# Attention stage on normed rows with joined weight matrices, router logits from extra columns, and part 1 routed in one chain

**Profiler page.** The page is one execution under the profiler, slowest core; times in us unless marked ns, Lnnn a source line. Parts: engine busy times, 40 slices in busy tenths (PEclk is TensorE's granted clock), DMA queues, the critical chain, the costliest instruction groups (busy, mean ns, idle before and its releaser), DMA issues.

```text
span 1483.2 us, 29794 instructions
## 1 busy us (share of the span) xinstructions
PE 1374.4 (93%) x7892; PEld 1175.1 (79%) x7893; DVE 772.2 (52%) x2094; ACT 572.3 (39%) x1224; POOL 646.9 (44%) x792
## 2 busy tenths in 40 slices
PE   6999888459997999999999999999899999999996
PEld 5888777348887888888888888888787787787775
DVE  2656664564443344444445444444666666666664
ACT  4877666222322232323322233233443343343441
POOL 2443146746777762541330234100464664554522
PEclk9999988569999899999999999999999999999998
DMA  8365344435666654764443343210343343343312
GB/s 268 118 213 158 95 151 165 154 113 186 203 210 210 218 190 142 217 186 134 139 125 99 105 141 96 81 55 27 73 114 84 104 117 81 99 120 78 99 46 57
DMA packets 152302, 195.37 MB, mean 132 GB/s; under 512 B 31681, under 2 KB 124993, under 8 KB 152257
## 3 DMA queue, kind: packets, MB, share of 16 engines
q0 software_dynamic: 42496, 102.79, 23.4%
q1 hardware_dynamic: 109760, 92.05, 20.3%
HBM read 130.30 MB, written 64.49 MB: 131 GB/s over the span
## 4 chain that ended last, share of the span: by engine, by line
PE 58%; POOL 3%; DVE 2%; issue 2%; ACT 2%; DMA 0%; DVEq 0%; ACTq 0%; POOLq 0%
PE bank L1165 31%; PE bank L1252 10%; PE bank L1290 6%; PE bank L1238 5%; PE bank L1189 3%; POOL work L726 2%; PE bank L1157 2%; PE bank L1262 1%; ACT xg L963 1%; ACT work L810 1%; DVE work L1675 1%; POOL rstd L564 0%; DMA w_hi<-in_w 0%; DVE work L1606 0%; POOL w_lo L621 0%
## 5 line engine op out<-in xcount | busy, mean ns | idle before, releaser
L918 ACT ACTIVATE hsT_hi<-bank 128x512 fp32r<-128x512 f32 x142 | 84.9, 598 | 398.4 <-PE bank L1189 398.4
L1631 DVE TENSOR_TENSOR work<-bank,work 128x512 f32<-128x512 f32 x142 | 98.2, 692 | 197.0 <-ACT work L913 98.3
L1165 PE MATMUL bank<-w_hi,xsT_hi 128*128 x568 | 190.7, 417 | 0.0
L1252 PE MATMUL bank<-gw_sb,work 128*128 128x256 f32 x768 | 180.4, 385 | 0.9 <-ACT work L958 0.9
L1165 PE MATMUL bank<-w_lo,xsT_hi 128*128 x568 | 179.4, 398 | 0.0
L1165 PE MATMUL bank<-w_hi,xsT_lo 128*128 x568 | 176.8, 393 | 0.0
L810 ACT ACTIVATE work<-work,shift,rstd 128x256 f32<-128x256 f32 x192 | 99.3, 589 | 169.8 <-POOL shift L568 169.8
L1252 PEld LDWEIGHTS bank<-gw_sb,work 128*128 128x128 f32 x768 | 141.0, 190 | 19.1 <-ACT work L958 1.1
L1624 DVE TENSOR_TENSOR hsT_lo<-bank,hsT_hi 128x512 fp32r<-128x512 f32 x142 | 98.2, 692 | 102.6 <-ACT hsT_hi L918 102.6
L592 POOL DMA_INDIRECT xs_dram<-xg,slot_now x128 | 126.3, 987 | 51.4 <-issue 33.0
L717 POOL DMA_INDIRECT work<-ys_dram,slot_now x128 | 125.8, 983 | 47.7 <-issue 34.1
(11 more groups left out here) (155 smaller groups left out, 2609.2 us busy)
## 6 DMA issues: line engine op xcount, KB each, us to landing
work<-in_w POOLq DMA_DIRECT2D x48, 512.0 KB, 6.0
w_hi<-in_w POOLq DMA_DIRECT2D x48, 512.0 KB, 6.3
work<-xs_dram SPq DMA_DIRECT2D x142, 128.0 KB
ys_dram<-work SPq DMA_DIRECT2D x142, 128.0 KB
work<-in_x SPq DMA_DIRECT2D x16, 512.0 KB, 3.9
x_dram<-work SPq DMA_DIRECT2D x16, 512.0 KB, 3.1
n_dram<-work SPq DMA_DIRECT2D x16, 512.0 KB, 3.2
xg<-n_dram POOLq DMA_DIRECT2D x16, 512.0 KB, 4.5
```

The source lines that it names most:

```text
L918: act.activation(hsT_hi[:, i.slot], bank[0][:, :], ACT.Copy).then_inc(hsT_hi_ready, 1)
L1165: mm = pe.matmul(to, a[:, k * P:(k + 1) * P], w[:, ds(w_columns + k * n, n)], start=(a is hi and w is w_hi and k == 0), stop=(a is lo and ...
L1252: mm = pe.matmul(bank[2 + pair][:, j * D:(j + 1) * D], hT[:, 2 * pair + j, k], gw_sb[:, layer, k], start=(k == 0), stop=(k == KD - 1))
L1631: dve.tensor_tensor(h_sb[:, i.slot], bank[4 + i.slot][:, :], g_sb[:, i.slot], ALU.mult).then_inc(h_done, 1)
```

**Starting point.**

| what | value |
|---|---|
| time, median of three (lowest to highest) | 1481.44 us (1481.18 to 1481.64) |
| span of the profiled execution | 1483.2 us |
| busy PE / DVE / ACT / POOL | 1374.4 / 772.2 / 572.3 / 646.9 us |
| stage A on PE ends; stage F's first expert matmul | 263.5 us; 313.96 us |
| one item of stage F on PE at full clock | 4.85 us |
| PE waits on POOL for expert weights, 345 to 800 us | 11.7 us in 2 waits, the longest 9.2 us |

**Reference program.**

```python
def _L0_gnn_ref(X, adj, mask, Wqk, Wv):       # X is layernorm(x)
    q, k = jnp.split(X @ Wqk, 2, axis=-1)
    v = X @ Wv
    agg = jnp.einsum('bij,bjd->bid', adj, k * mask[:, :, None])
    w = inv_scale * mask * jnp.einsum('bid,bid->bi', q, agg)
    return jax.nn.softmax(w, axis=1)[:, :, None] * v
...
x = x + _L0_gnn_ref(_layernorm(x), adj, nodemask, Wqk, Wv)        # attention: stage A
x = x + _L0_ffn_ref(_layernorm(x), wg, bg, w1, w3, w2)            # 8 experts, top 2: stage F
x = x + _L1_gnn_ref(_layernorm(x), adj, W1, b1, W2, b2, W3, b3)   # stage C
x = x + _L1_ffn_ref(_layernorm(x), Wg, bg, We, be)                # 16 experts by graph
```

**Change tried.** The transposes of the normed rows become the stationary operand. One pass of 512 moving columns gives both the query-key product `z` (with the joined matrix Wq Wk^T) and `v`. The adjacency then multiplies `z` directly, one matmul of 256 columns per tile. 16 further columns, from the gate matrix and from Wv times the gate matrix, give the router's logits without a transpose of the second norm; VectorE puts them together. Residual rows stay in a ring of seven groups, and both results are written in place. Part 0 becomes five groups (47 items), part 1 eleven (95 items), routed in one chain after the last group and ahead of stage F. GpSimd scatters part 0 from group 9; SyncE fills the expert rows of part 0 with zeros instead of eight padding scatters. Behind it GpSimd's order is: prepare expert 2, then two groups of scatters ahead of each of experts 3 to 7.

```diff
-FG = 6
+FG = 5
+XS = 7
...
-        EARLY, CONSTS = 3, 10
-        SCATTER_FROM = 12
-        SCATTER_TILES = ((0,), (1, 2), (3,))
-        ROWS_BEFORE_LOAD = (3, 2, 1, 2, 1)
-
-        EARLY_T = PART_T[1] - 2 * GT
-        ROUTE_TURNS = ((0, 0, PART_T[0]), (PART_T0[1], 0, EARLY_T), (PART_T0[1] + EARLY_T, EARLY_T, 2 * GT))
-        ROUTE_STEPS = (8, 9, 10, 11)
+        EARLY, CONSTS = 1, 10
+        SCATTER_FROM = 9
+        UNITS = 3
+        GROUPS_BEFORE_LOAD = (0, 2, 2, 2, 2, 2)
+        ROUTE_AT = 6
...
+            def zero_rows(part, first, tiles):
+                sp.dma_start(xs_dram[part][first * P:(first + tiles) * P, :].rearrange("(i p) n -> p i n", p=P),
+                             zero[:, :].unsqueeze(1).to_broadcast([P, tiles, D])).then_inc(rows_zeroed, 16)
...
+                if 3 <= g and ZERO_AT * (g - 3) < FI:
+                    zero_rows(0, ZERO_AT * (g - 3), min(ZERO_AT, FI - ZERO_AT * (g - 3)))
...
+            for g in range(GROUPS):
+                if g + 2 < GROUPS:
+                    rsqrt_x(g + 2)
+                if 1 <= g <= 6:
+                    split((g - 1) // 3, (g - 1) // 3, (g - 1) % 3)
+                if g in (0, 3):
+                    load_raw(g // 3)
+                    load_hi(g // 3, g // 3)
+                if g == 6:
+                    load_raw(2)
+                if g == SCATTER_FROM - 1:
+                    load_for_scatter(0)
+                    load_for_scatter(1)
+                if g == SCATTER_FROM:
+                    pool.wait_ge(routed, 1)
+                    pool.wait_ge(rows_zeroed, 16 * (1 + -(-FI // ZERO_AT)))
+                if g >= SCATTER_FROM:
+                    for u in range(UNITS - 1):
+                        scatter(unit // GT, unit % GT, 0)
+                        unit += 1
+                if g >= 1:
+                    rsqrt_x1(g - 1)
+                if g >= SCATTER_FROM and unit < GT * FG:
+                    scatter(unit // GT, unit % GT, 0)
+                    unit += 1
+            assert unit == GT * FG
+            rsqrt_x1(GROUPS - 1)
+
+            q = FG
+            for e, groups in zip(range(2, E0), GROUPS_BEFORE_LOAD):
+                for _ in range(groups):
+                    for j in range(GT):
+                        scatter(q, j, 1)
+                    q += 1
+                prepare(e, e, e % 2)
+                if e == 2:
+                    pool.wait_ge(routed, 2)
+            for q in range(q, GROUPS):
+                for j in range(GT):
+                    scatter(q, j, 1)
             pad(1)
-            prepare(E0 - 1, E0 - 1, 1)
...
+            for g in range(GROUPS):
+                copy_zv(GT * g)
+                copy_xnT(2 * g + 1)
+                if g + 1 < GROUPS:
+                    norm_x(g + 1, 0)
+                copy_zv(GT * g + 1)
+                if g >= 1:
+                    exp_w(g - 1)
+                if g == ROUTE_AT:
+                    route_exp_of(0, 0)
+                elif g == ROUTE_AT + 1:
+                    route_exp_of(0, 2)
+                copy_zv(GT * g + 2)
+                if g + 1 < GROUPS:
+                    copy_xnT(2 * g + 2)
+                    norm_x(g + 1, 1)
+                if g == ROUTE_AT:
+                    route_exp_of(0, 1)
+                copy_zv(GT * g + 3)
+                if g >= 2:
+                    norm_x1(g - 2)
 
 
...
-            def adj_and_transposes(g, j):
-
-                t = g.n * GT + j
...
-                wait(pe, tt_ready, t)
-                for k in range(KD):
-                    pe.matmul(bank[0][:, k * P:(k + 1) * P], xn[:, g.slot, j, k * P:(k + 1) * P],
-                              adj_sb[:, g.slot, j], start=True, stop=True)
-                for k in range(KD):
...
-                wait(pe, w_dot, t - 1)
-                wait(pe, v_ready, t - 1)
-                for k in range(KD):
-                    pe.matmul(bank[2 + j % 2][:, 0:D], tt[:, j, 0, k], mp[:, k], start=(k == 0), stop=(k == KD - 1))
-                for k in range(KD):
-                    mm = pe.matmul(bank[4 + j % 2][:, 0:D], tt[:, j, 1, k], wv_sb[:, k],
-                                   start=(k == 0), stop=(k == KD - 1))
-                mm.then_inc(uv_mm, 1)
...
+            def z_and_v(t):
+                pe.wait_ge(xnT_ready, t // 2 + 1)
+                wait(pe, v_ready, t - 2)
+                for k in range(KD):
+                    mm = pe.matmul(bank[2 + t % 3][:, :], xnT[:, t % GT, k], zvw[:, k, 0:2 * D],
+                                   start=(k == 0), stop=(k == KD - 1))
+                mm.then_inc(zv_mm, 1)
+
+            def gate_and_adj(t):
+
+                wait(pe, w_dot, t - 1)
+                wait(pe, xv_read, t // 2)
+                for k in range(KD):
+                    pe.matmul(bank56[:, t % 2, D:D + 2 * E0], xnT[:, t % GT, k], zvw[:, k, 2 * D:2 * D + 2 * E0],
+                              start=(k == 0), stop=(k == KD - 1))
+                g = t // GT
+                pe.wait_ge(z_ready, t + 1)
+                pe.wait_ge(adj_in[g % 2], 32 * (g // 2 + 1))
+                pe.matmul(bank56[:, t % 2, 0:D], adj_sb[:, g % 2, t % GT], z_sb[:, t % GT], start=True, stop=True
+                          ).then_inc(agg_mm, 1)
+
...
+
+            for i in range(2 * GROUPS):
+                g = i // 2
+                z_and_v(2 * i)
+                if i + 1 < 2 * GROUPS:
+                    xn_transposes(i + 1)
+                if i >= 1:
+                    gate_and_adj(2 * i - 1)
+                if i % 2 and g >= 1:
+                    p_to_columns(g - 1)
+                z_and_v(2 * i + 1)
+                if i % 2 == 0 and g >= 1:
+                    w_to_rows(g - 1)
+                gate_and_adj(2 * i)
+                if i == 2 * (ROUTE_AT + 1) + 1:
+                    pe.wait_ge(consts_in, 16 * CONSTS)
+                    route_counts(0)
+                if i == 2 * (ROUTE_AT + 2):
+                    route_ranks(0)
+            gate_and_adj(2 * i + 1)
             pe.wait_ge(routed, 1)
             pe.sem_inc(y_mm, 1)
+            pe.wait_ge(v_ready, TILES)
...
+            w_to_rows(GROUPS - 1)
+            p_to_columns(GROUPS - 1)
+            route_counts(1)
+            route_ranks(1)
             straight(0, 1, stage_f(True, False, False))
...
+            def dot_w(t):
+
+                dve.wait_ge(agg_mm, t + 1)
+                u = bank56[:, t % 2, 0:D]
+                dve.tensor_tensor_reduce(u, u, xn[:, t // GT % 2, t % GT], mask_s[:, t:t + 1], 0.0, ALU.mult, ALU.add,
+                                         w_col[:, t:t + 1]).then_inc(w_dot, 1)
+                if t % 2:
+                    dve.tensor_copy(xv_wg[:, t - 1:t + 1, :], bank56[:, :, D:D + 2 * E0]).then_inc(xv_read, 1)
 
...
+                def logits(self):
+
+                    dve.wait_ge(rstd2_done, (self.t0 + self.T) // GT)
+                    dve.wait_ge(consts_in, 16 * CONSTS)
+                    step(dve.tensor_tensor(self.k, ve1[:, self.all], rstd1[:, self.all], ALU.mult))
+                    step(dve.tensor_tensor(self.c, xv_wg[:, self.all, 0:E0], self.over_e(self.k), ALU.mult))
+                    step(dve.tensor_tensor(self.a, xv_wg[:, self.all, E0:2 * E0], self.over_e(p_col[:, self.all]),
+                                           ALU.mult))
+                    step(dve.tensor_tensor(self.c, self.c, self.a, ALU.add))
+                    step(dve.tensor_tensor(self.k, mv1[:, self.all, 0], mv2[:, self.all, 0], ALU.subtract))
+
...
+            route0, route1 = Route(0), Route(1)
+
...
+            for g in range(GROUPS):
+                if g >= 1:
+                    dot_w(GT * g - 2)
+                if g + 2 < GROUPS:
+                    stats_x(g + 2)
+                if g >= 1:
+                    dot_w(GT * g - 1)
+                    sub_max(g - 1)
+                if g == ROUTE_AT:
+                    route0.logits()
+                    route0.scores()
+                elif g == ROUTE_AT + 1:
+                    route0.choice(1)
+                elif g == ROUTE_AT + 2:
+                    route0.counts()
+                dot_w(GT * g)
+                if g >= 1:
+                    prob(g - 1)
+                if g == ROUTE_AT:
+                    route0.softmax()
+                    route0.choice(0)
+                elif g == ROUTE_AT + 1:
+                    route0.near(1)
+                    route0.weigh(1)
+                elif g == ROUTE_AT + 2:
+                    route0.own_ranks()
+                dot_w(GT * g + 1)
+                if g >= 1:
+                    add_x1(g - 1)
+                if g == ROUTE_AT:
+                    route0.near(0)
+                    route0.weigh(0)
+                elif g == ROUTE_AT + 2:
+                    route0.places()
+                    route0.slots()
+                    route0.tables()
+                if g >= 1:
+                    stats_x1(g - 1)
+            dot_w(TILES - 2)
+            dot_w(TILES - 1)
 
 
...
```

(241 more changed lines are left out.)

556 lines of the change are left out of this document (154 added, 402 removed).

**Forecast.** Stage A was reckoned from TensorE's matmuls, the stretch behind it by VectorE's chain, stage F by GpSimd's scatters and refills: 1481.4 - 33 - 2 + 30 = 1476 us, range 1450 to 1500.

**Effect.** The edit hardly moved the run time (-0.22%).

The changed kernel takes 1480.60 us (median of 20 runs, 1475.30 to 1485.38) against 1482.94 us before, measured beside it (1481.18 to 1489.71): a ratio of 0.9978, 95% interval 0.9968 to 0.9989. That is a real gain, but a small one: 2.3 us by the medians, 3.3 us by the ratio. The profiled executions flatter it.

What follows compares the result with a forecast made beforehand.

Steps and rivals of the forecast that it cites:

- Stage A was said to end near 231 us: Attention stage: 16 groups at 12.3 us, 14 us of start and 20 us of routing end it there, 33 us saved.
- The allowance of 20 us for the routing of part 0: In stage A: VectorE's routing of part 0, whose dot products hold a two-buffer bank, adds about 20 us.
- The stretch between stage A and stage F: VectorE's chain behind stage A: fewer turns but five more logit steps, 48 us against 50.5, 2 us saved.
- Stage F was said to lose 30 us: Expert stage: TensorE waits about 50 us for GpSimd's refills against 11.7 us before, less some clock loss.
- clock loss that the waiting would hide: In stage F: some of TensorE's clock loss disappears behind its longer waits, reducing the net loss to 30 us.
- its way to expert 7's weights: GpSimd in stage F: 31 + 91 + 119, less 3, is 238 us, against TensorE's 187 us for the experts before.
- The net, 5.4 us: Whole kernel: 1481.4 us less 33 and 2 saved, plus 30 lost, gives 1476 us; chance of faster 0.52.

**Why the prediction had the parts right and the net too large.**

**Main cause.** The rebuilt attention brings stage F's beginning forward by 41.0 us, and stage F gives 33.8 us of it back, so that 1482.94 us became only 1480.60. It gives it back because GpSimd's order in stage F feeds a part 0 of five groups too late. GpSimd idles for 72.8 us until expert 0 is done, and then puts two groups of scatters (11.3 us each) ahead of each refill of 14 to 15.5 us, while an expert of part 0 keeps TensorE busy for only 24 to 29 us. TensorE waits 39.5 us for weights, against 11.7 us before, and the items behind the long waits cost another 8.6 us, against 2.9. With nothing changed but that order (the wait for part 1's tables put ahead of the refills, and 3, 2, 1, 1, 1, 1 groups ahead of them) the waits fell to 5.7 us and the kernel took 1437.8 us.

**Stage A was said to end near 231 us by TensorE's matmuls, 12.3 us a group.** It ended at 226.5 us, and an undisturbed group took 12.28 us. That TensorE sets this pace is shown: 28.3 us of added matmuls made the undisturbed group longer by just their share and stage A 25.6 us longer; 37.8 us of added ScalarE copies left the group as it was and made stage A 4.4 us longer. The allowance of 20 us for the routing of part 0 was somewhat too large: with 16 groups at 12.28 us and 14 us of start, 16 us are left for it. What the prediction read wrongly is the stage before. It took 14.8 us for the pace of a group and stage A for no pure TensorE stream. An undisturbed group took 13.2 us there, and TensorE was busy in all of it; 14.8 us is an average with a slowed group in it. So the matmuls themselves save 0.92 us a group, 13.8 us over 15 groups, and 19.0 us come from groups slowed less. The sum did not suffer, as it was built on the new group's time. Which part of the change slows them less was not tested.

**The stretch between stage A and stage F was said to stay, at 48 us.** It is 46.5 us. The tables of part 1 now come ahead of stage F, and that costs less than their 7 us: with them put back behind the first item, stage F began 7.3 us earlier, but VectorE then made the second item wait, and the kernel gained 1.5 us by the ratios, 3.2 us by the medians.

**Stage F was said to lose 30 us, and this is the term that failed.** It lost 33.8 us between the two profiles, against a forecast net gain of only 5.4. The prediction took 50 us of waits, less the 11.7 us before, less another 8 us for clock loss that the waiting would hide. The mechanism was right, GpSimd idle until expert 0 is done and then held by its own order, and its way to expert 7's weights took 232.5 us from stage F's beginning, where 238 were said. But the waits are 39.5 us, 27.8 more than before instead of 38.3, and the clock went the other way: the items behind the four long waits took 7.68, 6.62, 6.77 and 6.88 us instead of 4.85, which is 5.7 us more loss than before where 8 us less was said. That the term came out near is thus partly luck, two errors of opposite sign. No run shows clock loss that waiting hides. In these items the mean granted clock was 0.61 to 0.72, between the levels of 1.2 and 2.4 GHz, and 1.00 in the three items behind the first of them. The Trainium skill, "TensorE: Matmul & The Clock Gate", section "HAM oscillation — how this bites in real kernels", says that idle gaps between bursts of matmuls make each burst begin at the lower clock; this trace agrees for the four long waits, with the 0.61 to 0.72; behind the one short wait, of 0.48 us, it shows no slow item (4.91 us).

**The net, 5.4 us, was too large.** The profiled pair moved by 7.2 us, because the gain ahead of stage F was also larger than said (41.0 us, not 35); the medians moved by 2.3 us and the ratio by 0.22%, about 3.3 us. Where a typical run loses the 4 to 5 us between the two is not shown. The sum takes the difference of a gain and a loss of 35 and 30 us, which came out 6 and 4 us off in the profiles, and the prediction put a chance of only 0.1 on a result near nothing. The changed kernel also scatters over 10 us from run to run. Part of that arises before stage F: in four executions with the same program up to there, the counts of part 1 started at 258.8, 259.3, 260.6 and 261.6 us. Why stage A varies so was not tested.

**The split in two parts.** With six groups in part 0 again, and GpSimd's order left as it is, the waits on GpSimd were 14.3 us and stage F 29 us shorter, though it began 12.4 us later, and the kernel took 1458.8 us. Against the kernel before, timed beside them, the longer part 0 thus gains 24 us and the better order 45; the loss is the meeting of a short part 0 with that order, and either one put right removes most of the loss in stage F.

**What to carry to other kernels.**

When a stage in front becomes faster, follow the engine that feeds the next stage in the order of its program: add up its instructions between two deliveries and set that against the consumer's time for one delivery. Idle time ahead of the first delivery is the cheapest thing to fill, from the moment at which later work is possible; here some 36 of the 72.8 us could be filled. Filling them with three groups of scatters was worth 22 us, and spreading the others, one group to a delivery and two behind the last, another 21. A time for one round of a loop is read from an undisturbed round, not from an average over a stretch. A forecast that is a small difference of two large terms should carry a large chance for no change.

**What the runs showed of the hardware.**

- An indirect scatter of 128 rows costs GpSimd about 1.27 us from issue to issue (0.97 us busy and 0.30 us of gap), so that scattering one group of four tiles to two places is 11 us of GpSimd's order, whatever the transfers themselves take.
- An f32 matmul of 16 moving columns is little cheaper than one of 128: the two of a tile's gate columns take 0.36 us from their start to the next start, two of 128 columns in the kernel before 0.45 us.
- A wait of 6 to 13 us cost TensorE another 1.8 to 2.9 us behind it, in the first item. With six groups in part 0 a wait of 4.7 us cost 2.8 us in the same way. Waits of 0.5 to 2.5 us cost less than 0.1 us.
